# Mixing contexts summed over the normalised rows, with the value matrix applied at the end

### What does this kernel compute?

```python
qkv = x @ Wqkv                       # x: the normalised rows
q, k, v = jnp.split(qkv, 3, axis=-1) # 8 heads of 32
q = jax.nn.softmax(q, axis=-1) * SCALE
k = jax.nn.softmax(k, axis=2)        # over the rows
context = jnp.einsum('bhnd,bhne->bhde', k, v)
out = jnp.einsum('bhde,bhnd->bhne', context, q)
out = out.transpose(0, 2, 1, 3).reshape(B, N, HEADS * DIM_HEAD)
out = out @ Wout
return _layernorm_gamma(out, gamma)
```

### What does the change do?

The first stretch multiplies by five matrices; the mixing values are neither made, copied nor stored. In the edge stretch the exponentials of the keys are multiplied with the normalised rows (256 columns and a column of ones) in place of the values (128 and ones), in two products, each followed by its own addition on VectorE; both use one place in PSUM. In turn 52 the sums are normalised, turned, multiplied by the value matrix, cut to their heads and multiplied by the output matrix. Products of zeros are placed before the scatters of the last turns, where TensorE also waits for the last products of queries and keys to be multiplied. In every turn VectorE scales the last quarter of the values before it adds up the scores of the last quarter, not after. The output matrices are centred in the edge stretch, and the first six blocks' shares are inverted ahead of the rest in the output stretch. Core of the diff:

```diff
-                (m.WP[:, :, 1024:1280], mix[:, :, 2 * D:3 * D]),
-                (m.WP[:, :, 1280:1536], mix[:, :, 0:D]),
+                (m.WP[:, :, 1024:1280], mix[:, :, 0:D]),
             )):
                 act.dma_start(out, src, allow_slow_non_contiguous=True).then_inc(wp_in[n // 2], 16)
             behind = (
...
-            def copy_mv(b):
-                u = b % 2
-                act.wait_ge(done, b + 1)
-                if b >= 2:
-                    act.wait_ge(mv_out[u], b // 2 * 16)
-                nc.scalar.activation(MV[:, u, :], PP[:, u, 4 * D:5 * D], ACT.Copy).then_inc(mv_copied, 1)
...
-                if g == 2:
-                    need(pe, mv_copied, b - 1)
+                lo, hi = g * 512, min((g + 1) * 512, 5 * D)
                 if b == 0:
-                    pe.wait_ge(wp_in[g], 16 * 2)
+                    pe.wait_ge(wp_in[g], 16 * (hi - lo) // D)
                 for k in range(2):
-                    ins = nc.tensor.matmul(PP[:, b % 2, g * 512:(g + 1) * 512], xt(b)[:, k, :],
-                                           m.WP[:, k, g * 512:(g + 1) * 512], start=(k == 0), stop=(k == 1))
+                    ins = nc.tensor.matmul(PP[:, b % 2, lo:hi], xt(b)[:, k, :],
+                                           m.WP[:, k, lo:hi], start=(k == 0), stop=(k == 1))
                 ins.then_inc(made_here, 1)
...
-            pool.wait_ge(stepped, STEPS)
             nc.gpsimd.memset(SAME, 0.0).then_inc(same, 1)
...
+            def keep_busy(n):
+
+                for _ in range(n):
+                    nc.tensor.matmul(PQ[:, 0, 0:AW], ZERO[:, 0:P], ZERO[:, 0:AW], start=True, stop=True)
...
+                        keep_busy(fill * (12 if sums[2] == 0 and j == 0 else 1))
                         scatter(*sums, j, to[j])
...
-            def context(i):
+            def context(i, k):
                 n = NLAST if isinstance(i, int) and i == MIX - 1 else P
-                pe.wait_ge(k_exp, i + 1)
-                pe.wait_ge(mv_in, i * 16 + 16)
-                pe.wait_ge(v_mulled, i * 4 + 4)
-                pe.wait_ge(rescaled, i + 1)
+                if k == 0:
+                    pe.wait_ge(k_exp, i + 1)
+                    pe.wait_ge(xn_in, i * 16 + 16)
+                    pe.wait_ge(v_mulled, i * 4 + 4)
+                    pe.wait_ge(rescaled, i + 1)
+                else:
+                    pe.wait_ge(summed, i * 2 + 1)
+                nc.tensor.matmul(PS_CTX, KX[0:n, k * P:(k + 1) * P], XN[0:n, :], start=True, stop=True).then_inc(ctx_out, 1)
+
+            def turn_context():
+                pe.wait_ge(mulled, 4 * TURNS)
+                pe.wait_ge(ctx_made, 2)
                 for k in range(2):
-                    ins = nc.tensor.matmul(PS_CTX[:, k * (P + 1):(k + 1) * (P + 1)], KX[0:n, k * P:(k + 1) * P], MV[0:n, k, :],
+                    for j in range(2):
+                        ins = nc.tensor.transpose(PQ[:, 1, j * D + k * P:j * D + (k + 1) * P], SUM[:, k, j * P:(j + 1) * P],
+                                                  m.ident[:, :])
+                ins.then_inc(ctx_turned, 1)
+
+            def context_values():
+                pe.wait_ge(copied, 1)
+                for k in range(2):
+                    for j in range(2):
+                        ins = nc.tensor.matmul(PQ[:, 1, 2 * D + k * P:2 * D + (k + 1) * P], m.Wmix[:, j, k * P:(k + 1) * P],
+                                               TURNED[:, j, k * P:(k + 1) * P], start=(j == 0), stop=(j == 1))
+                ins.then_inc(values_made, 1)
+
+            def mix_weights():
+                pe.wait_ge(ctxt_made, 1)
+                for k in range(2):
+                    ins = nc.tensor.matmul(PQ[:, 1, k * D:(k + 1) * D], CTXT[:, k, :], m.Wout[:, k, :],
                                            start=True, stop=True)
-                ins.then_inc(ctx_out, 1)
+                ins.then_inc(m_made, 1)
...
-                    extra[3][2] = lambda: context(c)
+                    extra[3][2] = lambda: context(c, 0)
+                    extra[3][3] = lambda: context(c, 1)
                 if soft:
                     extra[0][0] = lambda: turn_scores(c)
-                at, to = slot(grow[0], sums[0], at, to, extra[0], grow[1], sums[1])
-                at, to = slot(grow[1], sums[1], at, to, extra[1], grow[2], sums[2])
-                at, to = slot(grow[2], sums[2], at, to, extra[2], grow[3], sums[3])
-                slot(grow[3], sums[3], at, to, extra[3])
+                if isinstance(i, int) and i == TURNS:
+                    extra[0][1] = turn_context
+                    extra[0][3] = context_values
+                    extra[1][3] = mix_weights
+                ending = isinstance(i, int) and i >= TURNS - 1
+                quiet = int(ending and not k_part)
+                at, to = slot(grow[0], sums[0], at, to, extra[0], grow[1], sums[1], quiet)
+                at, to = slot(grow[1], sums[1], at, to, extra[1], grow[2], sums[2], quiet)
+                if ending:
+                    pe.wait_ge(mulled, 4 * TURNS - (1 if k_part else 0))
+                at, to = slot(grow[2], sums[2], at, to, extra[2], grow[3], sums[3], int(ending))
+                slot(grow[3], sums[3], at, to, extra[3], fill=int(ending))
...
-            pe.wait_ge(ctx_made, 2)
-            for k in range(2):
-                ins = nc.tensor.transpose(PQ[:, 0, k * P:(k + 1) * P], CTX[:, k, :], m.ident[:, :])
-            ins.then_inc(ctx_turned, 1)
-            pe.wait_ge(ctxt_made, 1)
-            for k in range(2):
-                ins = nc.tensor.matmul(PQ[:, 1, k * D:(k + 1) * D], CTXT[:, k, :], m.Wout[:, k, :], start=True, stop=True)
-            ins.then_inc(m_made, 1)
...
-            def context_sum(i):
-                dve.wait_ge(ctx_out, i + 1)
-                need(dve, summed, i)
-                nc.vector.tensor_tensor(SUM, SUM, PS_CTX.rearrange("p (k w) -> p k w", k=2), ALU.add).then_inc(summed, 1)
+            def context_sum(i, k):
+                dve.wait_ge(ctx_out, i * 2 + (k + 1))
+                need(dve, summed, i * 2 + (k - 1))
+                nc.vector.tensor_tensor(SUM[:, k, :], SUM[:, k, :], PS_CTX, ALU.add).then_inc(summed, 1)
...
+            def context_done():
+                dve.wait_ge(summed, 2 * MIX)
+                for k in range(2):
+                    t.inc(nc.vector.reciprocal(RDEN[:, k:k + 1], SUM[:, k, D:D + 1]))
+                t.wait()
+                for k in range(2):
+                    nc.vector.tensor_scalar(SUM[:, k, 0:D], SUM[:, k, 0:D], RDEN[:, k:k + 1], None, ALU.mult).then_inc(ctx_made, 1)
+
+            def context_turned():
+                dve.wait_ge(ctx_turned, 1)
+                nc.vector.tensor_copy(TURNED, PQ[:, 1, 0:2 * D].rearrange("p (j w) -> p j w", j=2)).then_inc(copied, 1)
+
+            def context_heads():
+                dve.wait_ge(values_made, 1)
+                dve.wait_ge(same, P // DH + 1)
+                nc.vector.tensor_tensor(CTXT, PQ[:, 1, 2 * D:3 * D].rearrange("p (k c) -> p k c", k=2),
+                                        SAME.rearrange("p (o c) -> p o c", o=1).broadcast_to([P, 2, P]), ALU.mult).then_inc(ctxt_made, 1)
+
+            def centre(w):
+                t.link(nc.vector.tensor_reduce(MEAN, w[:, :, :], AX, ALU.add))
+                t.link(nc.vector.tensor_scalar(MEAN, MEAN, 1.0 / D, None, ALU.mult))
+                for k in range(2):
+                    t.inc(nc.vector.tensor_scalar(w[:, k, :], w[:, k, :], MEAN[:, k:k + 1], None, ALU.subtract))
+                t.wait()
...
-                if k_part:
-                    add_up(i, u, 3)
                 if soft:
                     weigh(c, v, 3)
                 if k_part:
+                    add_up(i, u, 3)
+                if mix:
+                    context_sum(c, 0)
+                if k_part:
                     add_up(i, u, 2)
                 if mix:
-                    context_sum(c)
+                    context_sum(c, 1)
                 if at_most(i, MIX - 1):
                     context_key(i)
...
+            centre(m.Wo)
...
+            dve.wait_ge(m_made, 1)
+            t.link(nc.vector.tensor_copy(m.Wmix[:, :, :], PQ[:, 1, 0:2 * D].rearrange("p (k c) -> p k c", k=2)))
+            centre(m.Wmix)
             dve.wait_ge(stepped, STEPS)
-            for k in range(2):
-                t.inc(nc.vector.reciprocal(RDEN[:, k:k + 1], SUM[:, k, P:P + 1]))
-            t.wait()
-            dve.wait_ge(same, P // DH + 1)
-            for k in range(2):
-                nc.vector.scalar_tensor_tensor(out=CTX[:, k, :], in0=SUM[:, k, 0:P], scalar=RDEN[:, k:k + 1], in1=SAME,
-                                               op0=ALU.mult, op1=ALU.mult).then_inc(ctx_made, 1)
-            dve.wait_ge(ctx_turned, 1)
-            nc.vector.tensor_copy(CTXT, PQ[:, 0, 0:D].rearrange("p (k t) -> p k t", k=2)).then_inc(ctxt_made, 1)
-            dve.wait_ge(m_made, 1)
```

(122 more changed lines are left out.)

7 lines of the change are left out of this document (removed).

### Where does the old version spend its time?

One profiled execution on the slowest core, in us unless ns is written; L12 is line 12 of the kernel. 1 busy time (PEld: TensorE's weight loads), 2 busy tenths in 40 slices (PEclk: granted clock), 3 DMA queues, 4 the chain that ended last, 5 costly groups with the idle time before them and its releaser, 6 DMA issues. The chain is left out here.

```text
span 1905.9 us, 34672 instructions
## 1 busy us (share of the span) xinstructions
PE 1691.8 (89%) x6805; PEld 1057.2 (55%) x6806; DVE 1372.8 (72%) x2646; ACT 1089.2 (57%) x2758; POOL 1009.0 (53%) x1104
## 2 busy tenths in 40 slices
PE   6999995999899999999899999999999799719997
PEld 3444443555555555555555555555555388606765
DVE  5756536888888888888888888888888379961111
ACT  3444444666666666666666666666665389902221
POOL 3111135777667667767667666776663044404332
PEclk9999998999999999999999999999998599959999
DMA  7565568888888888888888888788883069722110
GB/s 225 194 217 189 175 224 254 235 235 233 230 230 232 239 235 233 227 231 234 234 228 235 238 237 231 230 231 232 233 235 102 29 171 249 215 68 67 49 51 32
DMA packets 215274, 374.89 MB, mean 197 GB/s; under 512 B 33761, under 2 KB 139466, under 8 KB 215162
## 3 DMA queue, kind: packets, MB, share of 16 engines
q0 software_dynamic: 70592, 232.25, 42.4%
q1 hardware_dynamic: 140522, 139.01, 23.9%
q10 hardware_dynamic: 4080, 2.76, 0.5%
HBM read 311.06 MB, written 63.65 MB: 197 GB/s over the span
## 5 line engine op out<-in xcount | busy, mean ns | idle before, releaser
L968 POOL DMA_INDIRECT arena<-kv_rows,source x816 | 800.1, 981 | 355.7 <-issue 218.0
L1112 PE MATMUL PACC<-arena 128*128 (+1 forms) x1664 | 596.4, 441 | 9.5 <-DVE PACC L1311 2.7
L1098 PE MATMUL PQ<-block_rows,arena 128*128 x1664 | 509.9, 396 | 55.3 <-DVE arena L1237 48.7
L1019 ACT ACTIVATE block_rows<-PACC x832 | 319.8, 384 | 369.8 <-PE PACC L1118 310.2
L1098 PEld LDWEIGHTS PQ<-block_rows,arena 128*128 128x128 f32 x1664 | 298.7, 191 | 111.7 <-issue 69.7
L1112 PEld LDWEIGHTS PACC<-arena 128*128 128x128 f32 x1664 | 259.4, 193 | 54.4 <-issue 43.6
L1251 DVE TENSOR_TENSOR arena<-arena,PSM 128x1056 f32<-128x1056 f32 x208 | 259.1, 1247 | 27.8 <-PE PSM L1170 27.7
L1237 DVE TENSOR_TENSOR arena<-PQ,arena 128x1024 f32<-128x1024 f32 x208 | 253.9, 1221 | 25.3 <-DVE w_project L1291 15.1
L520 PE MATMUL PP<-w_project,arena 128*128 128x512 f32 x588 | 263.9, 598 | 0.4 <-DVE arena L682 0.4
L1243 DVE TENSOR_REDUCE w_project<-arena 128x32 f32<-128x1024 f32 x208 | 252.0, 1212 | 0.0
L1118 PEld LDWEIGHTS PACC<-arena 1*128 1x128 bf16 x832 | 75.6, 91 | 292.2 <-issue 292.2
(11 more groups left out here) (264 smaller groups left out, 1957.8 us busy)
## 6 DMA issues: line engine op xcount, KB each, us to landing
arena<-rel_rows SPq DMA_DIRECT2D x104, 256.0 KB, 5.0
arena<-kv_rows,source POOLq DMA_INDIRECT x832, 4.0
kv_rows<-arena SPq DMA_DIRECT2D x49, 260.0 KB, 2.1
w_project<-chunk_tables SPq DMA_DIRECT2D x52, 132.0 KB
xn_rows<-arena SPq DMA_DIRECT2D x49, 128.5 KB
xn_rows<-arena SPq DMA_DIRECT2D x49, 128.0 KB, 1.9
mix_v_rows<-arena SPq DMA_DIRECT2D x49, 128.0 KB, 2.0
mix_k_rows<-arena SPq DMA_DIRECT2D x49, 128.0 KB, 1.9
```

The lines of the kernel that those rows point to most:

```text
L968: nc.gpsimd.indirect_dma_start(out=RING[:, u * GROUP + j, :], out_offset=None, in_=m.kv_d[:, :], in_offset=bass.IndirectOffsetOnAxis(ap=m. ...
L1019: nc.scalar.activation(m.QA[:, ds(w // 4, AW)], PA[:, ds(bank(w % 4), AW)], ACT.Copy).then_inc(shut, 1)
L1098: ins = nc.tensor.matmul(PQ[:, q % 2, j * D:(j + 1) * D], OHT[:, q // 2, 4 * (q % 2) + j, :], m.QA[:, ds(start, D)], start=True, stop=True)
L1112: nc.tensor.matmul(PA[:, ds(bank(v % 4), AW)], OH[:, q // 2, 4 * (q % 2) + j, :], m.arena[:, ds(place + (4 * q + j) * KVW + D, AW)], start ...
```

### How long did it take before?

| what | value |
|---|---|
| time, median of 3 runs (lowest, highest) | 1909.32 us (1898.7, 1910.61) |
| profiled execution, its own time | 1907.64 us |
| its span | 1905.9 us |
| busy: TensorE, VectorE, ScalarE, GpSimd | 89%, 72%, 57%, 53% |
| TensorE busy, 100 to 200 us (first stretch) | 97.47 us of 100 |
| TensorE, VectorE busy, 360 to 1430 us (edge turns) | 979.67, 925.60 us of 1070 |
| granted TensorE clock, 360 to 1430 us | 1.00 |
| granted TensorE clock, 1480 to 1500 us (last turns) | 0.50 |
| last scatter step; first Wo product of the output stretch | 1508.45 us; 1525.61 us |

### What happened to the run time?

The edit cost 0.96% of the run time.

The changed kernel takes 1925.13 us (median of ten runs, 1920.08 to 1928.55), the kernel before 1908.76 us in as many runs (1898.7 to 1915.12). The ratio is 1.0096, with a 95% interval from 1.0074 to 1.0119: slower by one per cent, where 2% faster was forecast. The profiled execution took 1926.9 us, its span is 1925.2 us.

The account below looks back on a forecast made before the run. It took TensorE's columns to bound the projections and VectorE's serial work the edge turns; -40 + 21 - 10 - 5.5 - 3.5 = -38 us gave 1871 us, 8 times in 10 between 1855 and 1888.

Parts of the forecast that it names:

- TensorE's extra columns fall into its idle time for nothing: Edge stretch turns: TensorE waits 0.88 us idle for VectorE's product, so its added columns were to cost no time.
- +21 us in the turns, 0.4 to 0.5 us each: Edge stretch, 49 turns: a second VectorE addition of 0.41 us and a short hand-over lengthen the serial work.
- The round trip named as the strongest danger: Edge turns: second context product waits for first sum, 1.6 us each, +78 us, 1938 us; slower by over 1%: 0.03.
- -40 us in the projections: Projection stretch: narrower TensorE passes save 38 us over 42 main-loop blocks and some 2 us in the last seven.
- the very price that the forecast had for a block: Projection stretch: four passes per block become half as wide, 0.9 us less per block.
- 2 us of gain expected: Last seven projection blocks: some 2 us saved, where VectorE, stores and the row gather soon limit.
- columns are the time over all 42 blocks: Projection main loop: TensorE is busy almost without a gap, so fewer columns save 38 us.
- the price of a column: Projection stretch: a TensorE pass over 512 columns costs 0.45 us, one over 256 costs 0.22 us.
- -10, -5.5 and -3.5 us at the end: Zeros hold the last turns' clock, -10; mixing-weight chain under the scatter, -5.5; earlier output-stretch preparation, some -3.5 us.
- The forecast's term for the last turns: 28 scatter steps, 1470 to 1508 us: if zero products hold the clock, -10 us net of zeros and context work.

Follow-up runs that it names:

- second series: The unchanged kernel before, timed again on another chip beside the last two follow-up kernels: 1907.48 us.

### Why was the prediction wrong?

**The main cause is the granted TensorE clock in the middle turns of the edge stretch.** The change lets TensorE wait once per turn where it waited twice (1.75 us in place of 0.80 and 0.88 us). Around the end of that wait the clock falls to 0.50, for some 3.4 us, 28 times in 47 middle turns; 38 of the 47 have a mean clock below 1.00, since some falls touch two turns, and the mean between 360 and 1300 us is 0.96 where it was 1.00. Eight products of zeros in the wait, with nothing else changed, brought the clock to 1.00 and the kernel from 1925.13 to 1887.56 us, which is 0.9886 of the kernel before (0.986 to 0.9913). They gave back 38.9 us of the 71.7 us that 51 turns had lost. The step that failed is the one that let TensorE's extra columns fall into its idle time for nothing: the forecast asked how much idle time there was, and not in how many pieces, and had no term for the clock. With the clock held the kernel is still 17 us above the forecast of 1871 us. That part of the miss is two sizes: the turns grew by 32.8 us and not 21, and the projections gave back 26.6 us and not 40.

**What merged the waits is the order of two VectorE operations.** The prediction read past it: the change scales the last quarter of the values before it adds up the last scores. With that swap alone in the kernel before, the time rose from 1909.51 to 1971.45 us at a clock of 0.93, and zeros in the wait took it back to 1926.22 us. In the 51 turns, 41.1 of 63.5 us came back, so about two thirds of that loss are shown to be the clock; the rest appears as ScalarE's and TensorE's waits behind a later load of the relative rows. The swap alone does not have these waits (10.3 us for ScalarE, against 61.7 us with the zeros and 21.8 us before), and what makes that load late was not isolated. Put back in the changed kernel, the old order keeps the clock at 0.99 but lets VectorE wait 1.05 us for the first context product, and the time stays at 1928.38 us.

**"+21 us in the turns, 0.4 to 0.5 us each": the mechanism was right, the size too small, and a term was missing.** The 51 turns grew by 71.7 us. With the clock held they grew by 32.8 us, 0.64 us each. VectorE's second addition takes 0.42 us and its wait for the first context product 0.20 us, 0.62 us together, which fits but is a sum of two rows, not a test; cutting 0.27 us off the second addition shortened a turn by 0.19 us on average, in one execution of each kernel. The round trip named as the strongest danger, 1.6 us per turn, did not occur: the wait it left is the 0.20 us.

**"-40 us in the projections": the size was wrong, -26.6 us.** TensorE's passes did become shorter, busy time fell from 263.9 to 227.7 us, and 35 blocks take 168.2 us in place of 197.0 us, counted from the turning of the ninth block to that of the forty-fourth. But up to there nothing was gained, the ninth is turned at 59.4 us and was at 58.4 us: VectorE waits in its order of work for the gathered edge rows, which land at about 52.5 us in both kernels. The wait was 1.20 us and is 6.38 us. TensorE stands still behind it for 6.83 us, and then works 5.89 us at half the clock, which by estimate costs half of that, 2.9 us. With these the 35 blocks would have gained 31.7 us, 0.91 us each, the very price that the forecast had for a block. After them nothing more was gained either (1.3 us lost, 2 us of gain expected). The step that failed is the claim that columns are the time over all 42 blocks; the price of a column was right.

**"-10, -5.5 and -3.5 us at the end": right in sum, -23.1 us against -19, with one cause not confirmed.** From the last turned scores to the last step it took 38.2 us and takes 25.7 us; from there to the first Wo product it took 17.2 us and takes 6.6 us, since the mixing weights are ready before the last step. The clock in this stretch is 1.00, not 0.50. But without the products of zeros in the last turns the kernel took 1926.51 us, no different from 1925.13 us. In that run the clock fell to 0.50 at about 1507 us and was back at 1515 us, when the four transposes of the contexts and the eight passes with the value matrix had run between the scatters. That these denser products bring the clock back is not shown, and they are not needed for it: in the kernel before with the two VectorE operations swapped and zeros in the middle turns only, the clock fell to 0.50 at about 1490 us and was back at 1494 us with nothing but the old scatter running, and the same stretch took 22.55 us. So a full clock is worth 15.7 us there, and what granted it in each kernel stays open. It is not sure that the kernel before always lacks it either: of its seven runs in the second series three took 1897 us, at a mean clock over the kernel of 0.967 to 0.971, and four 1907 to 1913 us, at 0.961 to 0.963. The forecast's term for the last turns thus rests in part on which of the two was profiled.

The Trainium skill, in "TensorE: Matmul & The Clock Gate", section "HAM oscillation — how this bites in real kernels", tells of a kernel whose TensorE waits for a load once per tile, some 3 to 5 us, and starts every next tile at the low clock. The trace of the swap alone agrees on the repeated fall, but at a shorter wait than the Trainium skill's: 1.67 us in most turns, 47 falls in 47 turns, and 0.93 as the mean clock. And a repeated wait was not enough by itself: with the old order put back in the changed kernel, 1.76 us of waiting ahead of the queries left the clock at 0.99.

### What carries over to other kernels?

In a loop in which TensorE hands over to another engine, look at how its idle time is distributed, not only at its sum, and read the granted clock over single turns after every reordering, even one on another engine. Where one long wait remains, a few products of zeros inside it are a cheap test: if the time falls and the granted clock rises with it, the clock was a cause. They may cost something themselves: with the two operations swapped they gave back 41.1 us of 63.5, and other waits grew. So what does not come back isn't yet shown to have another cause. And when a stretch is to become faster, look for the loads in it that land at a fixed moment; up to there it will not become faster.

### What did the runs show of the hardware that was not expected?

- The same idle time can cost nothing or some 2%. With 1.8 us of idle TensorE per turn in two pieces the clock stayed at 1.00; with the same 1.8 us in one piece it fell 47 times in 47 turns (0.93 on average), and a turn took 23.9 us in place of 22.4 us. At least 41.1 of the 63.5 us that 51 turns lost are the clock.
- The fall is not settled by one wait's length. Waits of 1.67 us were followed by half the clock in every turn of one kernel; waits of 1.76 us, with another of 0.80 us some 4 us earlier, only 5 times in 47 turns. In the changed kernel itself, where the wait is 1.75 us in nearly every turn, the clock fell 28 times in 47, and turns of 23.05 us (clock 1.00) and 24.85 us (0.91) stand side by side. What decides between them stays open.
- A TensorE shown as busy without a gap doesn't surely win its clock back by that alone. In the kernel with the swap and the zeros, three steps of the scatter took from 1490.05 to 1493.68 us at half the clock, and the next ran at the full one. The kernel before, in the window view of its last turns, did the same scatter for ten us at a time at half the clock, and it did not come back up to the last step at 1508.45 us:

```profile
1470.00:1480.00 10.00, 10.00 (x27) 5.03 (x27) 4.62 (x13) 3.04 (x9) 0.00 (x0) 0.50 0.00 0
...
1490.00:1500.00 10.00, 10.00 (x24) 4.81 (x24) 0.00 (x0) 3.48 (x9) 0.00 (x0) 0.50 0.00 0
```
